# Row maxima flipped by VectorE and carried by two transfers per pair, in an attention and feed-forward block on eight cores

### Which function is being tuned?

```python
# x is (16, 512, 128) float32; 16 heads of 8; the hidden layer has 512 units
x = x + 0.5 * ffn(layernorm(x), W1, b1, W2, b2)
x = x + attn(layernorm(x), wq, bq, wk, bk, wv, bv, wo, bo)
x = x + 0.5 * ffn(layernorm(x), W1, b1, W2, b2)

def attn(x, ...):
    q, k, v = (x @ w.T + b, split into 16 heads)
    scores = (q @ k.T) / 4
    return (softmax(scores) @ v, heads side by side) @ wo.T + bo

def ffn(x, W1, b1, W2, b2):          # W1, W2 rounded to -1, 0, 1 times their mean magnitude, here to -1, 0, 1
    return gelu(x @ W1.T + b1) @ W2.T + b2
```

### What was edited?

The two engines that flip the maxima of a pair, TensorE and ScalarE, are replaced by VectorE: `flip_max` makes two transposes of 64 partitions by 32 columns, in blocks of 32 by 32, from `m_stage` (now 32 columns wide, of which 16 are used) into halves of `m_turned`. They come after the reduction of the unit that follows the pair. Two transfers then carry the 32-column pieces to their rows. The ring holds scores alone. The order of the drain, after unit 63, is changed too.

```diff
-TURN = 6
+FLIP = 4
...
-        m_stage = sb("m_stage", [P, 2, 2 * PARTS * T], F32R)
-        m_turned = sb("m_turned", [2 * PARTS * T, 2, P])
+        m_stage = sb("m_stage", [P, 2, BLOCK], F32R)
+        m_turned = sb("m_turned", [P // 2, 2, 2, BLOCK])
...
+        def max_transfer(e, v, n):
+            g, hh = divmod(v, PAIRS)
+            to = q_rows[MAX_ROWS, g, hh, :].bitcast(F32).rearrange("r (j h n i) -> r j h n i", j=T, h=2, i=BLOCK)
+            e.dma_start(to[:, :, :, n, :], m_turned[n * BLOCK:n * BLOCK + 2 * PARTS * T, v % 2, :, :]).then_inc(m_in[v % 2], 16)
...
             def load_max(v):
-                g, hh = divmod(v, PAIRS)
-                if v < LAST_PAIR:
-                    e.wait_ge(bank_used, place["max", v] + 1)
-                else:
-                    e.wait_ge(last_max_out, 1)
-                e.dma_start(q_rows[MAX_ROWS, g, hh, :].bitcast(F32).rearrange("r (j l) -> r j l", l=P),
-                            m_turned[:, v % 2, :]).then_inc(m_in[v], 16)
+                e.wait_ge(m_flipped, v + 1)
+                for n in range(2):
+                    max_transfer(e, v, n)
...
-            def max_out(n, v):
-
-                if v >= 2:
-                    e.wait_ge(m_in[v - 2], M_IN)
-                e.wait_ge(bank_filled, n + 1)
-                e.activation(m_turned[:, v % 2, :], ring_bank(n)[0:2 * PARTS * T, 0:P], ACT.Copy).then_inc(bank_used, 1)
...
+            def flip_max(v):
+
+                e.wait_ge(m_low, v + 1)
+                if v >= 2:
+                    wait_max(e, v - 2)
+                for h in range(2):
+                    i = e.transpose(m_turned[:, v % 2, h, :], m_stage[h * P // 2:(h + 1) * P // 2, v % 2, :].bitcast(F32))
+                i.then_inc(m_flipped, 1)
...
                     reduce_scores(index)
+                    v, after = divmod(index - FLIP, UNITS_OF_PAIR)
+                    if v >= 0 and after == 0:
+                        flip_max(v)
...
-            e.wait_ge(last_max_turned, 1)
-            e.wait_ge(m_in[LAST_PAIR - 2], M_IN)
-            e.tensor_copy(m_turned[:, LAST_PAIR % 2, :], s_pair[0][0:2 * PARTS * T, 1, 0:P]).then_inc(last_max_out, 1)
+            flip_max(LAST_PAIR)
...
             att_residual_piece(0, st_bank[0])
+            att_residual_piece(1, st_bank[1])
             statistics_piece(0)
-            att_residual_piece(1, st_bank[1])
             statistics_piece(1)
...
-            def turn_max(v):
-
-                n = place["max", v]
-                ring_free(n)
-                e.wait_ge(m_low, v + 1)
-                e.transpose(ring_bank(n)[0:2 * PARTS * T, 0:P], m_stage[:, v % 2, :].bitcast(F32), ident[:, :])\
-                    .then_inc(bank_filled, 1)
...
+            shifted(UNITS - 7, 0)
+            turn_attn(A, s_pair[0][:, 0, :])
             weighted(GROUPS - 2, 2)
-            e.wait_ge(s_used, len(taken))
-            e.wait_ge(m_low, LAST_PAIR + 1)
-            e.transpose(s_pair[0][0:2 * PARTS * T, 1, 0:P], m_stage[:, LAST_PAIR % 2, :].bitcast(F32), ident[:, :])\
-                .then_inc(last_max_turned, 1)
-            shifted(UNITS - 7, 0)
             shifted(UNITS - 7, 1)
             shifted(UNITS - 6, 0)
             shifted(UNITS - 6, 1)
-            turn_attn(A, s_pair[0][:, 0, :])
             shifted(UNITS - 5, 0)
+            weighted(GROUPS - 2, 3)
+            project_out(A, s_pair[0][:, 1, :])
             shifted(UNITS - 5, 1)
-            weighted(GROUPS - 2, 3)
-            e.wait_ge(last_max_out, 1)
-            project_out(A, s_pair[0][:, 1, :])
             shifted(UNITS - 4, 0)
             shifted(UNITS - 4, 1)
+            turn_o(GROUPS - 2, s_pair[0][:, 0, :])
             shifted(UNITS - 3, 0)
-            turn_o(GROUPS - 2, s_pair[0][:, 0, :])
...
```

More of the change, by code:

```diff
@@ L49, in build @@
     ROWS_IN = 16 * 2 * TERMS
-    M_IN = 16
+    BLOCK = 32
+    M_IN = 16 * 2
     OF_GROUP = 2 * PAIRS * DH
@@ L172, in build @@
         k_first, q_first = sem("k_first"), sems("q_first", PAIRS)
-        rows_in, m_in = sems("rows_in", GROUPS), sems("m_in", GROUPS * PAIRS)
+        rows_in, m_in = sems("rows_in", GROUPS), sems("m_in", 2)
         rows_clear = sems("rows_clear", NB)
         s_ps, s_used = sem("s_ps"), sem("s_used")
-        last_max_turned, last_max_out = sem("last_max_turned"), sem("last_max_out")
-        m_high, m_low = sem("m_high"), sem("m_low")
+        m_high, m_low, m_flipped = sem("m_high"), sem("m_low"), sem("m_flipped")
         bank_filled, bank_used, pv_done = sem("bank_filled"), sem("bank_used"), sem("pv_done")
@@ L192, in turned_at, with place @@
             return g if g >= 0 and rest == 0 else None
[L194 to L201, removed]
+        ring = [(u, s) for u in range(UNITS) for s in range(2)]
+        def place(u, s):
+            return 2 * u + s
         taken, score_place = [], {}
@@ L212, in score_bank @@
             return s_pair[n % 2]
-        drain = place["scores", UNITS - LEAD, 0]
+        drain = place(UNITS - LEAD, 0)
         drain_banks = [st_bank[(drain + n) % ST_BANKS] for n in range(ST_BANKS)] + [s_pair[1][:, s, :] for s in range(2)]
@@ L227, in build, with wait_max @@
         HALF = slice(0, L // 2), slice(L // 2, L)
+        def wait_max(e, v):
+            e.wait_ge(m_in[v % 2], M_IN * (v // 2 + 1))
+        def max_transfer(e, v, n):
+            g, hh = divmod(v, PAIRS)
+            to = q_rows[MAX_ROWS, g, hh, :].bitcast(F32).rearrange("r (j h n i) -> r j h n i", j=T, h=2, i=BLOCK)
+            e.dma_start(to[:, :, :, n, :], m_turned[n * BLOCK:n * BLOCK + 2 * PARTS * T, v % 2, :, :]).then_inc(m_in[v % 2], 16)
         block = ctx.enter_context(nc.Block())
@@ L372, in split_max @@
                 if v >= 2:
-                    e.wait_ge(bank_filled, place["max", v - 2] + 1)
-                stage = m_stage[:, v % 2, :].rearrange("p (s t j) -> p s t j", s=2, t=PARTS)
+                    e.wait_ge(m_flipped, v - 1)
+                stage = m_stage[:, v % 2, 0:2 * PARTS * T].rearrange("p (s t j) -> p s t j", s=2, t=PARTS)
                 e.tensor_copy(stage[:, :, 0, :], row_max[:, v % 2, :, :]).then_inc(m_high, 1)
@@ L515, in o_out @@
                     e.activation(o_sb[:, cols], shared[:, cols], ACT.Copy).then_inc(o_out_done, 1)
[L517 to L525, removed]
+            parts_high(B, att[B].k_ps, k_parts, bk_c, att[B].k_hi, st_bank[1])
+            whole_out(B, 1, st_bank[1])
+            whole_out(B, 2, shared)
+            for n, (u, s) in enumerate(ring):
                 exponential(n, u, s)
@@ L950, in shifted @@
                 if kt == 0 and s == 0:
-                    e.wait_ge(m_in[v], M_IN)
-                n = place["scores", u, s]
+                    wait_max(e, v)
+                n = place(u, s)
                 ring_free(n)
@@ L966, in weighted @@
                         e.wait_ge(o_out_done, 2 * g)
-                e.wait_ge(bank_used, place["scores", UNITS_OF_GROUP * g + UNITS_OF_PAIR + kt, 1] + 1)
+                e.wait_ge(bank_used, place(UNITS_OF_GROUP * g + UNITS_OF_PAIR + kt, 1) + 1)
                 cols = slice(half * L // halves, (half + 1) * L // halves)
@@ L1058, in _ @@
                 u = k - LEAD
[L1059 to L1062, removed]
+                turned = turned_at(k)
                 if u >= 0:
@@ L1070, in _ @@
                 if turned is not None:
-                    if turns_max:
-                        turn_max(v)
                     turn_o_between(turned)
@@ L1110, in _ @@
             weighted(GROUPS - 1, 0)
-            weighted(GROUPS - 1, 1)
             shifted(UNITS - 1, 0)
             shifted(UNITS - 1, 1)
+            weighted(GROUPS - 1, 1)
             turn(A, second, in_one(s_pair[0][:, 1, :]))
@@ L1125, in _ @@
             turn_attn_piece(0, st_bank[2])
-            hidden_high(A, second, range(3, 4))
             hidden_low(A, second, range(1, 2))
             turn_attn_piece(1, shared)
+            hidden_high(A, second, range(3, 4))
             project_out_piece(0, st_bank[0])
-            ffn_out(A, second, in_one(st_bank[2]), (0,), range(0, 1))
             project_out_piece(1, st_bank[1])
             hidden_low(A, second, range(2, 3))
+            ffn_out(A, second, in_one(st_bank[2]), (0,), range(0, 1))
+            ffn_out(A, second, in_one(st_bank[2]), (0,), range(1, 2))
             hidden_low(A, second, range(3, 4))
-            ffn_out(A, second, in_one(st_bank[2]), (0,), range(1, 2))
             ffn_out(A, second, in_one(st_bank[2]), (0,), range(2, 3))
@@ L1141, in _ @@
             ffn_out_piece(0, st_bank[1], range(1, 2))
+            ffn_out_piece(0, st_bank[1], range(2, 3))
             hidden_piece(1, last.h_ready)
-            ffn_out_piece(0, st_bank[1], range(2, 3))
             ffn_out_piece(0, st_bank[1], range(3, 4))
```

### What does the profiler show before the change?

The page is one execution under the profiler, slowest core; times in us unless marked ns, Lnnn a source line. Parts: engine busy times, 40 slices in busy tenths (PEclk is TensorE's granted clock), DMA queues, the critical chain, the costliest instruction groups (busy, mean ns, idle before and its releaser), DMA issues.

```text
span 142.5 us, 3032 instructions; the slowest of 8 cores (141.6 to 142.5 us)
## 1 busy us (share of the span) xinstructions
PE 135.4 (95%) x1060; PEld 75.8 (53%) x1060; DVE 108.6 (76%) x187; ACT 107.4 (75%) x221; POOL 50.2 (35%) x85
## 2 busy tenths in 40 slices
PE   4969999998999999999999999999999999999992
PEld 4958997565544334434334344344344335359891
DVE  0874446996999999999999899899899525558711
ACT  4079347699798888888988889789789599765460
POOL 7839689876676622412110100101101100602500
PEclk9999999999999999999999999999999999999999
DMA  3940000103133323231132230000000000000012
GB/s 119 229 152 0 5 0 9 44 18 94 37 82 77 92 45 70 72 87 37 45 93 55 64 77 18 2 7 0 2 2 5 2 2 2 2 5 0 0 74 74
DMA packets 4551, 6.41 MB, mean 45 GB/s; under 512 B 1112, under 2 KB 1976, under 8 KB 4536
## 3 DMA queue, kind: packets, MB, share of 16 engines
q1 hardware_dynamic: 4536, 6.22, 16.9%
HBM read 1.78 MB, written 0.52 MB: 16 GB/s over the span
## 4 chain that ended last, share of the span: by engine, by line
PE 86%; ACT 4%; DMA 4%; DVE 2%; issue 1%; SPq 1%; DVEq 0%
PE shared L974 25%; PE st_bank L955 19%; PE s_pair L924 11%; PE st_bank L828 5%; DMA h<-in_w 4%; PE st_bank L834 3%; PE s_pair L985 3%; PE st_bank L1046 3%; PE shared L828 3%; PE st_bank L944 2%; PE s_pair L800 2%; PE s_pair L806 1%; ACT xn L428 1%; PE shared L844 1%; PE s_pair L955 1%; PE s_pair L1038 1%
## 5 line engine op out<-in xcount | busy, mean ns | idle before, releaser
L670 DVE TENSOR_REDUCE row_max<-s_pair 128x2 f32<-128x1024 f32 x64 | 77.0, 1224 | 6.2 <-PE s_pair L924 4.7
L499 ACT ACTIVATE probs<-st_bank 128x512 f32<-128x512 f32 x122 | 66.1, 602 | 11.2 <-PE st_bank L955 8.4
L955 PE MATMUL st_bank<-q_rows,k_rows 64*128 64x512 f32 x122 | 44.7, 451 | 0.3 <-ACT probs L499 0.3
L924 PE MATMUL s_pair<-k_rows,q_rows 64*128 64x512 f32 x128 | 43.3, 452 | 0.2 <-DVE k_rows L616 0.2
L974 PE MATMUL shared<-probs,v_aug 128*32 128x256 f32 (+1 forms) x456 | 38.8, 417 | 0.0
L955 PEld LDWEIGHTS st_bank<-q_rows,k_rows 64*128 64x128 f32 x122 | 18.8, 184 | 22.3 <-ACT probs L499 15.8
L375 POOL CAST m_stage<-row_max 128x8 fp32r<-128x8 f32 x16 | 3.1, 191 | 57.7 <-DVE row_max L670 57.7
L974 PEld LDWEIGHTS shared<-probs,v_aug 128*32 128x32 f32 x456 | 9.2, 108 | 18.7 <-ACT probs L499 12.2
L924 PEld LDWEIGHTS s_pair<-k_rows,q_rows 64*128 64x128 f32 x128 | 17.0, 184 | 3.1 <-issue 1.3
L422 ACT ACTIVATE h<-s_pair,const 128x512 f32<-128x512 f32 x12 | 7.6, 690 | 5.1 <-PE s_pair L806 2.8
L314 POOL TENSOR_TENSOR rstd<-var_eps,minus_half 128x4 f32<-128x4 f32 x5 | 5.1, 1026 | 11.2 <-DVE var_eps L583 11.1
(11 more groups left out here) (144 smaller groups left out, 171.5 us busy)
## 6 DMA issues: line engine op xcount, KB each, us to landing
q_rows<-q_parts SPq DMA_DIRECT2D x28, 64.0 KB, 2.0
k_rows<-k_parts SPq DMA_DIRECT2D x28, 64.0 KB, 2.0
const<-in_consts SPq DMA_DIRECT2D x1, 640.0 KB, 7.0
res<-in_x SPq DMA_DIRECT2D x2, 256.0 KB, 3.3
h<-in_w SPq DMA_DIRECT2D x2, 256.0 KB, 5.9
q_rows<-m_turned SPq DMA_DIRECT2D x16, 8.0 KB
out<-res SPq DMA_DIRECT2D x1, 256.0 KB, 2.0
out<-res SPq DMA_DIRECT2D x2, 128.0 KB, 1.7
```

Of the source, the lines that this page charges most:

```text
L499: e.activation(probs[:, v % PROB_SLOTS, kt, s, :], ring_bank(n)[:, :], ACT.Exp, scale=SCALE)\
L670: e.tensor_reduce(row_max[:, v % 2, :, t], score_bank(n)[:, :, :], AX.X, ALU.max).then_inc(s_used, 1)
L924: i = e.matmul(score_bank(n)[:, s, :], q_rows[rows, g, hh, t * P:(t + 1) * P], k_rows[rows, g, hh, :], start=True, stop=True)
L955: e.matmul(ring_bank(n)[:, :], k_rows[rows, g, hh, kt * P:(kt + 1) * P], q_rows[rows, g, hh, :], start=True, stop=True).then_inc(bank_fill ...
```

### How fast was the old version?

| | before |
|---|---|
| median of 3 runs | 144.06 us (144.01 to 144.14) |
| time of the profiled execution | 144.28 us |
| span of its slowest core | 142.5 us (cores 141.6 to 142.5) |
| TensorE busy | 135.4 us (95%) |
| VectorE busy | 108.6 us (76%) |
| ScalarE busy | 107.4 us (75%) |
| GpSimd busy | 50.2 us (35%) |

### What was predicted before the run?

VectorE was taken to bound the loop: 10.72 + 0.40 = 11.12 us per group, 0.19 more than before, over about seven groups +1.3 us, drain about 0. Forecast 145.3 us, range 143.8 to 147.0.

### Faster or slower?

Run time went up by 1.4%.

| | before | after |
|---|---|---|
| median | 144.14 us (144.01 to 144.39, 5 runs) | 146.41 us (145.13 to 146.62, 5 runs) |
| ratio | | 1.0138, 95% interval 1.0097 to 1.0179 |
| span of the slowest core, profiled execution | 142.5 us | 144.6 us |
| fastest core's span, same execution | 141.6 us | 142.1 us |
| TensorE busy | 135.4 us | 134.3 us |

The account below looks back on a forecast made before the run.

Parts of the forecast that it names:

- the 1.3 us that the forecast added: Main loop, 36 to 113 us: about seven groups of eight units, each 0.19 us longer, add 1.3 us.
- VectorE is as full as TensorE: Main loop: VectorE's group is the same 10.93 us as TensorE's, with a floor of 10.72 us without the new work.
- The price of a pair of transposes: Main loop on VectorE: a pair's two transposes take 0.2 us, an estimate; 0.40 us per group.
- Small operations in a row of four: Smallest operations on SBUF, 0.16 us alone, about 0.10 us each in such a row; basis for the transposes' 0.2 us.
- The sum was 11.12 us per group: Main loop: VectorE's floor of 10.72 us plus 0.40 us for transposes gives 11.12 us, 0.19 more than before.
- The 0.28 us of idle time after the scaling stays: VectorE's 0.28 us idle per group stays, because the output's transpose holds one of the two score banks.
- the 0.42 us that TensorE stopped doing: Main loop: two 0.21 us transposes of maxima leave each group; TensorE alone would save 0.42 of 10.93 us.
- The forecast's faster outcome: Transposes add under 0.1 us and idle 0.28 us shrinks: group near 10.51 us, time 142.5 us; chance of faster 0.18.
- The drain: about 0: Drain: loses the last 0.21 us transpose and its copy, new order leaves TensorE the same work; about 0.
- The transfers land in time: Transfers of maxima start about when the one transfer did, or earlier, and should land within their nine steps.

Follow-up runs that it names:

- the first comparison: The changed kernel against the kernel before, five runs each: 146.41 against 144.14 us, ratio 1.0138.
- the kernel with eight of them: The changed kernel plus eight idle-time 128x128 matmuls on TensorE, two in each of steps 11 to 14: 145.32 us, ratio 1.0052 to the kernel before.

### Why the direction was right and the sum was not

The forecast was 145.3 us, slower; measured was 146.41 us, slower by 1.4% (1.0% to 1.8%). The direction was forecast for VectorE's added work, and at full clock that work did make the kernel slower, by 0.56 us in place of the 1.3 us that the forecast added. The rest of the loss has a cause that the forecast didn't have. The two errors stand on opposite sides of the forecast, so that the result came within 1.1 us of it is partly luck.

**The main cause of the measured loss wasn't in the forecast: TensorE's clock fell to half for up to some 7 us on some cores.** The forecast held TensorE's clock at full and asked only who waits for whom. In the changed kernel TensorE waited 0.3 us per step for score banks between 40 and 44 us; there or just behind it the granted clock fell to 0.50 on some cores (a mean of 0.976 or 0.987 over the span), and with it the slowest of eight spans went to 144.4 to 144.8 us in four of five executions, where a core at full clock took 142.8 us in the median. Four matmuls put into those waits, with no other edit, took the time from 146.83 to 144.88 us on the same chip and kept the clock on 79 of 80 cores. So about 2 of the 2.6 us lost on that chip were the clock. It isn't the VectorE transposes as such: with them taken out of the changed kernel, 2 of 32 cores still fell, and with them added to the kernel before, which still flips its maxima on TensorE, none of 32 did. That speaks for the flip on TensorE as work that also kept its clock up; no run puts it alone back into the changed kernel. How much waiting it takes stays open: with the transposes added to the kernel before, TensorE stood idle for 0.6 of the 6 us from 38 to 44 us and no core lost its clock, while the kernel without transposes, with 0.3 us idle there in its profiled execution, lost it on one core in each of two other executions.

The Trainium skill, "TensorE: Matmul & The Clock Gate", section "What's actually happening", says that the slow clock is the default state and activity releases it, with two levels only. The traces agree: on the slowest core the clock fell from 1.00 to 0.50 behind a stretch in which TensorE was busy 1.55 of 2 us, and the 2 us averages between the two levels are those in which it changed. The same section says that the monitor runs freely and doesn't restart with the kernel; that would fit cores with the same waits of which one falls and the next doesn't, but no run here tests it.

**"VectorE is as full as TensorE": wrong for the kernel before.** The forecast read the reduction's pitch, about 1.24 us, as VectorE's own, and made 10.72 us its least time per group. The pitch was TensorE's: a unit there is 0.43 + 0.23 + 0.57 = 1.23 us, and a reduction that lasts 1.23 us leaves no gap to see. Where scores lay ready, reductions started 1.13 us apart. VectorE had about 0.1 us of room per unit, 0.8 us per group.

**The price of a pair of transposes: 0.2 us forecast, 0.44 us measured** between reductions whose scores lay ready. Each lasts 203 ns, and the first starts 0.04 us after the reduction ahead of it has ended (43.05 to 43.09 us on core 3), where the next reduction would have started 0.08 us before that end. Small operations in a row of four, at 0.10 us each, were the wrong stand-in. This error and the one before have opposite signs. The sum was 11.12 us per group, the measured group is 10.99 (10.93 before): +0.06 and not +0.19. VectorE's own time in it is about 8 x 1.13 for the reductions, 2 x 0.44 for the transposes and 0.92 from a reciprocal to the next reduction, 10.84 us, an estimate from these rows; the rest it waits. With the transposes taken out the group was 10.66 us. That adding them costs 0.33 us per group whether TensorE flips too or not, and not the 0.88 us of their own time, fits two engines that wait for each other through two score banks; this reading is argued, not tested by a run with a third bank.

**"The 0.28 us of idle time after the scaling stays": right.** It was 0.28 us with the transposes taken out and 0.36 us in the changed kernel. With them taken out TensorE still waited for a reduction ahead of each transpose of a group's output; that is the likely reason why the removal alone gave 0.27 us per group of the 0.42 us that TensorE stopped doing. At full clock it is worth 2.4 us in all (ratio 0.9837). The forecast's faster outcome, 142.5 us with a group near 10.51 us, doesn't add up either: seven groups at 0.42 us less would be 141.1 us.

**Before the groups settle** the loop lost more than its steady pitch says. On core 3 the first reduction started 0.16 us earlier than before and the first reciprocal 0.38 us later, 0.54 us lost; the five groups after that add only 0.29 us. From 38 us up to that reciprocal VectorE has no score to wait for and pays each pair's 0.44 us in full. The forecast spread one figure over the whole loop.

**"The drain: about 0": nearly.** It takes 28.76 us, 0.32 less. With the old order put back it took 29.02 us, so 0.26 us is the order and 0.06 the transpose that left.

**"The transfers land in time": not on every core.** TensorE's weight loads waited 0.8 us for them on the slowest core and 1.0 us on core 3, in two places each, and no transfer of maxima is a step of core 3's chain that ended last. On core 0 of the same execution, at full clock, one is; first from its chain, then from TensorE's timeline:

```profile
57.52 1.69 DMA q_rows<-m_turned
59.25 0.49 PE L945 MATMUL st_bank<-q_rows,k_rows 64*128 64x512 f32 x1 [0.45 <-DMA q_rows<-m_turned]
```

That pair's transposes had ended before 54 us, but SyncE issued other transfers first and came to its two at 56.53 us. The group took 11.51 us there. On core 5 TensorE waited 0.33 us for the same transfer and the group took 11.39 us; the groups behind it took 10.99 us. So a late transfer cost these cores 0.4 to 0.5 us; neither was the slowest, and it has no part in the time of that execution.

By core 3 of the two profiled executions: +0.54 ahead of the groups, +0.29 in them, +0.08 from the last reciprocal to the drain's first product and -0.32 in the drain is +0.59 us from the first reduction to the end. (Core 3's whole span grew by 0.43 us, as its first reduction came 0.16 us earlier; that start differs by up to 1 us between the cores of one execution.) The kernel with the four matmuls, at full clock, measured +0.56 us. The rest, up to the 2.0 us of the first comparison, is the clock.

### What carries over to other kernels?

Work taken off TensorE where it then waits can cost the clock: before moving work away, look for stretches in which the next engine sets the pace, and fill them if the clock falls. A pitch between back-to-back operations is the engine's own only where its input lay ready; compare it with the sum of the producer's step. In a kernel timed by its slowest core, look at every core's clock first: one core of eight at 0.976 sets the time. A core that isn't the slowest can show a cost of its own, such as a late transfer, that is absent from the page of the slowest.

### What did the runs show of the hardware that was not expected?

- With the same waits of 0.3 us per step, the clock fell on some cores and not on others: of the 72 cores in nine executions of the changed kernel, 16 stood at 0.976 or 0.977 and 9 at 0.986 or 0.987. One fall to 0.976 cost 1.6 to 2.9 us of the core's span against the median core at full clock.
- Two 128x128 float32 matmuls of idle work took 0.64 us (40.98 to 41.62 us in the timeline of the kernel with eight of them); one in each of four steps was enough to hold the clock in nine of ten executions.
- VectorE's 64x32 float32 transpose took 203 ns; two of them between reductions of 128x1024 out of PSUM added 0.44 us. Such reductions last 1.21 us and start 1.13 us apart where their input lies ready.
